# A feed-forward / attention / feed-forward block: one static order behind chunk 0, maxima and projections inside feed-forward chunks, row-tiled scores

### What does this kernel compute?

```python
x = x + 0.5 * ffn(layernorm(x))       # ffn: (gelu(x Wg^T) * (x Wu^T)) Wd^T, hidden 2048
x = x + attention(layernorm(x))       # 16 heads of 16, causal, softmax over keys, then w_out
x = x + 0.5 * ffn(layernorm(x))       # the same ffn weights
```

### What does the change do?

Behind feed-forward chunk 0, a generator `the_order` writes one static list at build time that every engine walks, and the loops over chunks are gone. The chunks come in the order of `MAIN`. Items of three queues are put between the tiles of a feed-forward chunk: the output path of the attention chunk before (`chain`), the projections of the last chunk (`project_in`), and the maxima (`todo`); maxima also go into attention steps. The scores of two heads are two matmuls over 64 rows each, into two banks that one exponential of 2 x 512 columns reads; the mask becomes four small matmuls over 64 rows. The doubled query stacks go. In the feed-forward chunks the high part moves from VectorE to ScalarE and the low part from VectorE to GpSimd. During attention chunks a maxima pair is reduced bank by bank, in feed-forward chunks as one reduction.

```diff
+        MAIN = [("ffn", 1), ("ffn", 2), ("attention", 0), ("ffn", 3), ("attention", 1), ("ffn", 4), ("attention", 2),
+                ("ffn", 5), ("attention", 3), ("ffn", 6), ("ffn", 7)]
         def max_units(c, g):
+            return [(TPC * c + q, hp, CT * part, min(CT, P * (TPC * c + q + 1) - CT * part), part)
+                    for q in range(TPC) for part in range(c + 1) for hp in range(2)]
...
+            def fill_ffn():
+                done = 0
+                while done < 2:
+                    for queue in (chain, project_in, todo):
+                        if queue and start_of(queue[-1]) <= pe + 0.05 and (queue[-1][0] != "max" or dve <= pe + 2.0):
+                            done += queue[-1][0] not in ("negate", "statistics", "rows")
+                            put(queue.pop())
+                            break
+                    else:
+                        return
...
+                        for hp in range(2):
+                            b = 2 * hp
+                            run("rows", 0.03 + w / 2400 + 0.07 * (j >= TPC * c), max(bank_end[b], bank_end[b + 1]))
+                            act = bank_end[b] = bank_end[b + 1] = max(act, pe + LAG) + 0.19 + 2 * w / 1200
+                            exp_end.append(act)
+                            order.append(("scores", t, hp, None))
+                            if hp == 1 and pv_next < t:
+                                pv()
+                            owed = sum(item[1] <= n + 1 for item in todo)
+                            left = 2 * (last_step - t) - hp - 1
+                            fill_attention(bank_end[2 - b], 1.0 if owed > left else 0.0)
...
@@ scalar: exponentials, and the high part in feed-forward chunks
+                    b = 2 * (pair % 2)
+                    act.activation(p_ring[:, pair % 8, :, 0:w],
+                                   ps[:, 512 * b:512 * b + 1024].rearrange("p (a q) -> p a q", a=2)[:, :, 0:w],
+                                   ACT.Exp, scale=EXP_SCALE).then_inc(s_p, 1)
+                act.activation(inter[:, 0, n, :], prod_ring[:, n % 3, :], ACT.Copy).then_inc(s_ihigh, 1)
@@ gpsimd: the low part
+                    pool.tensor_tensor(inter[:, 1, u, :], prod_ring[:, u % 3, :], inter[:, 0, u, :],
+                                       ALU.subtract).then_inc(s_inter, 1)
@@ tensor: maxima and scores
-                            last = pe.matmul(dst, qreg[:, c % 2, h % 2, pair, q0:q0 + P], kreg[:, pair, m:m + w],
-                                             start=True, stop=not 0 <= diag < w)
+                    for a in range(2):
+                        rows = slice(64 * a, 64 * a + 3 * HD)
+                        last = pe.matmul(bank(at[a], w), qreg[c % 2][rows, pair, q0:q0 + P], kreg[rows, pair, k0:k0 + w],
+                                         start=True, stop=part < c)
             def masked(dst, tri):
-                return pe.matmul(dst, tri[:, :], big_id[:, :], start=False, stop=True)
+                for u in range(2):
+                    for a in range(2):
+                        rows = slice(64 * a, 64 * a + 64)
+                        last = pe.matmul(dst[a][:, 64 * u:64 * u + 64], tri[rows, u, :], big_id[rows, :],
+                                         start=False, stop=u == 1)
+                return last
-                last = pe.matmul(dst, kreg[:, pair, P * j:P * j + P], qreg[:, c % 2, h % 2, pair, q0:CT],
-                                 start=True, stop=not diag)
+                dst = [bank(2 * (b % 2) + a, CT - q0) for a in range(2)]
+                for a in range(2):
+                    rows = slice(64 * a, 64 * a + 3 * HD + 2)
+                    last = pe.matmul(dst[a], kreg[rows, pair, P * j:P * j + P], qreg[c % 2][rows, pair, q0:CT],
+                                     start=True, stop=j < TPC * c)
...
+            for (kind, n, u, at), had in zip(order, before):
+                if kind == "gate":
...
+                    gate(n, u)
+                elif kind == "up":
+                    up(n, u)
+                elif kind == "down":
+                    down(n, *u)
+                elif kind == "scores":
+                    scores(n, u, had)
+                elif kind == "pv":
+                    weighted_values(n, had)
+                elif kind in SLOTTED:
+                    planned(kind, n, u, at, had)
```

More of the change, by code:

```diff
@@ L56, in macaron_block @@
         xres = sb("xres", [P, TT * D], f32)
-        yn = sb("yn", [P, TPC, D], f32)
-        xT = sb("xT", [P, 2, 2, KT, CT], f16)
+        xT = [sb(f"xT{k}", [P, 2, KT, CT], f16) for k in range(2)]
         wg = sb("wg", [P, 2, KT, F], f16)
@@ L216, in columns @@
[L216 to L240, removed]
@@ L243, in macaron_block @@
[L243 to L260, removed]
@@ L261, in macaron_block @@
[L261 to L270, removed]
@@ new lines, in macaron_block, with in_two @@
+        order = the_order()
+        slots = [(kind, n, u, at) for kind, n, u, at in order if kind in SLOTTED]
+        written = {(kind, n): k + 1 for k, (kind, n, _, _) in enumerate(slots) if kind != "max"}
+        def in_two(kind, at):
+            return kind == "max" and at not in ((4, 5), (6, 7))
+        freed_at, place, reads, latest = [], {}, 0, {}
+        for kind, n, u, at in slots:
+            freed_at.append(max(latest.get(b, 0) for b in at))
+            for k, b in enumerate(at):
+                latest[b] = reads + (k + 1 if in_two(kind, at) else 1)
+            reads += 2 if in_two(kind, at) else 1
+            if kind != "max":
+                place[kind, n] = reads
@@ new lines, in macaron_block @@
+        before, seen = [], {"pairs": 0, "groups": 0, "downs": TPC, "slots": 0, "low": 0, "projected": 0}
+        for kind, n, u, at in order:
+            before.append(dict(seen))
+            if kind == "scores":
+                seen["pairs"] += 1
+            elif kind == "pv" and u:
+                seen["groups"] += 1
+            elif kind == "down" and u[1] == 3:
+                seen["downs"] += 1
+            elif kind in SLOTTED:
+                seen["slots"] += 1
+                if 4 in at:
+                    seen["low"] = sum(2 if in_two(x[0], x[3]) else 1 for x in slots[:seen["slots"]])
+                if kind == "project":
+                    seen["projected"] = seen["slots"]
@@ L312, in stack_source, with spread @@
                     .rearrange("m (p a d) t -> a d (m p) t", a=2, d=HD)[half]
[L314 to L324, removed]
+            def spread(c):
+                cols = slice(CT * c, CT * (c + 1))
+                sp.wait_ge(s_slot_read, place["qk", c])
+                sp.dma_start(qk_dram[:, :, :, cols].rearrange("s m p t -> p s m t"), qk_flat).then_inc(s_qk_out, 16)
+                if c == 0:
+                    sp.wait_ge(s_ones, 6)
+                sp.wait_ge(s_qk_out, 16 * (c + 1))
                 for half in range(2):
@@ L336, in _ @@
[L336 to L348, removed]
@@ L350, in _ @@
-            for n in range(NGRP):
+                        sp.dma_start(kreg[r:r + HD, :, cols],
+                                     stack_source(c, 2, half, (0, 0, 1)[row])).then_inc(s_kstack[c], 16)
+                if c >= 2:
+                    sp.wait_ge(s_score, 2 * first_step[NG * (c - 1)])
+                for half in range(2):
+                    for row in range(3):
+                        r = 64 * half + HD * row
+                        sp.dma_start(qreg[c % 2][r:r + HD, :, :],
+                                     stack_source(c, 0, half, (0, 1, 0)[row])).then_inc(s_qstack[c], 16)
@@ L357, in _, with store @@
                                  m_rows[16 * a:16 * a + 16, n % 2, :]).then_inc(s_mdma[n % 2], 16)
[L358 to L361, removed]
-            for c in range(NCH):
+            def store(c):
                 sp.wait_ge(s_resid, 1 + TPC * (NCH + c + 1))
@@ L367, in _ @@
                   .then_inc(s_store, 16)
+            for kind, n, u, at in order:
+                if kind == "v":
+                    spread(n)
+                elif kind == "rows":
+                    load_maxima(n)
+                elif kind == "down" and n >= NCH and u == (TPC - 1, 3):
+                    store(n - NCH)
             sp.wait_ge(s_store, 16 * NCH)
@@ new lines, in _ @@
+            for (kind, n, u, at), had in zip(order, before):
+                if kind == "statistics":
+                    normalise(pool, own, n, JOBS[n][0])
+                elif kind == "up":
+                    k = n * NT + u
+                    pool.wait_ge(s_ihigh, k + 1)
+                    if u == NT - 2 and had["projected"]:
+                        pool.wait_ge(s_slot, had["projected"])
+                    pool.tensor_tensor(inter[:, 1, u, :], prod_ring[:, u % 3, :], inter[:, 0, u, :],
+                                       ALU.subtract).then_inc(s_inter, 1)
+                    if n == 1:
+                        constants(u)
@@ L489, in copy_o @@
             c, g = n // NG, n % NG
```

(209 more changed lines are left out.)

623 lines of the change are left out of this document (321 added, 302 removed).

### Where does the old version spend its time?

One profiled execution on the slowest core, in us unless ns is written; L12 is line 12 of the kernel. 1 busy time (PEld: TensorE's weight loads), 2 busy tenths in 40 slices (PEclk: granted clock), 3 DMA queues, 4 the chain that ended last, 5 costly groups with the idle time before them and its releaser, 6 DMA issues.

```text
span 1100.4 us, 16127 instructions
## 1 busy us (share of the span) xinstructions
PE 1028.3 (93%) x6214; PEld 472.8 (43%) x6214; DVE 716.2 (65%) x1138; ACT 447.6 (41%) x859; POOL 111.3 (10%) x140
## 2 busy tenths in 40 slices
PE   3789999999988589999999999999999999999998
PEld 2346545454555244433333323333324454544544
DVE  6975473736547488888887888888803836546362
ACT  2223120202133356565577666677795202112120
POOL 4647110100051000100000000000000100001000
PEclk9889999999999799999999999999999999999999
DMA  7000000000039401000020000000000000000000
GB/s 236 1 0 2 1 1 1 0 0 1 1 71 158 89 11 25 9 1 2 1 31 1 1 1 1 2 1 1 1 1 1 1 1 20 1 19 0 20 1 20
DMA packets 22060, 20.19 MB, mean 18 GB/s; under 512 B 4328, under 2 KB 21736, under 8 KB 21992
## 3 DMA queue, kind: packets, MB, share of 16 engines
q1 hardware_dynamic: 18792, 16.13, 7.5%
q10 hardware_dynamic: 3200, 3.15, 0.9%
HBM read 12.78 MB, written 6.29 MB: 17 GB/s over the span
## 4 chain that ended last, share of the span: by engine, by line
PE 82%; DVE 10%; DMA 4%; issue 1%; POOL 1%; ACT 1%; SPq 1%; DVEq 0%; ACTq 0%; POOLq 0%
PE ps L1081 12%; PE ps L970 10%; PE ps L1045 10%; PE ps L1067 10%; PE ps L934 10%; PE ps L936 10%; PE ps L935 10%; PE ps L971 5%; DVE m_part L846 4%; DMA qk_split<-wreg 3%; PE ps L1054 2%; DVE oT L631 1%; PE ps L928 1%; PE ps L1013 1%; PE ps L919 1%
## 5 line engine op out<-in xcount | busy, mean ns | idle before, releaser
L566 ACT ACTIVATE wreg<-ps 128x512 f32<-128x512 f32 (+3 forms) x640 | 303.9, 536 | 153.0 <-PE ps L1067 78.0
L846 DVE TENSOR_REDUCE m_part<-ps 128x1 f32<-128x1024 f32 (+7 forms) x320 | 326.6, 1060 | 57.1 <-PE ps L1054 28.7
L521 ACT ACTIVATE wreg<-ps,gelu_in 128x512 f32<-128x512 f32 x128 | 88.2, 689 | 357.9 <-PE ps L936 357.9
L1067 PE MATMUL ps<-qreg,kreg 128*128 128x512 f16 (+3 forms) x640 | 181.0, 351 | 14.7 <-DMA qreg<-m_rows 13.0
L718 DVE SCALAR_TENSOR_TENSOR wreg<-ps,kappa,wreg 128x512 f32<-128x512 f32 x128 | 96.0, 750 | 147.0 <-PE ps L936 147.0
L1045 PE MATMUL ps<-kreg,qreg 128*128 128x512 f16 (+3 forms) x640 | 174.8, 350 | 7.8 <-DVE m_part L846 5.6
L970 PE MATMUL ps<-wd,qreg 128*128 128x512 f16 x512 | 166.8, 379 | 0.0
L1081 PE MATMUL ps<-wreg,v 128*17 128x512 f32 (+3 forms) x1280 | 149.8, 534 | 0.8 <-ACT oT L493 0.8
L971 PE MATMUL ps<-wd,qreg 128*128 128x256 f16 x512 | 139.6, 273 | 0.0
L1067 PEld LDWEIGHTS ps<-qreg,kreg 128*128 128x128 f16 x640 | 58.9, 97 | 135.4 <-ACT wreg L566 91.5
L934 PE MATMUL ps<-xT,wg 128*128 128x512 f16 x256 | 98.7, 386 | 2.4 <-issue 2.4
(11 more groups left out here) (133 smaller groups left out, 929.3 us busy)
## 6 DMA issues: line engine op xcount, KB each, us to landing
qk_split<-wreg SPq DMA_DIRECT2D x4, 1024.0 KB, 10.2
kreg<-qk_split SPq DMA_DIRECT2D x24, 128.0 KB, 4.2
qreg<-qk_split SPq DMA_DIRECT2D x24, 128.0 KB, 8.8
xres<-in_L_attn_x ACTq DMA_DIRECT2D x4, 512.0 KB, 8.5
out_x<-xres SPq DMA_DIRECT2D x4, 512.0 KB, 3.0
kreg<-in_L_ffn_up_W_packed ACTq DMA_DIRECT2D x4, 256.0 KB, 6.8
kreg<-in_L_ffn_gate_W_packed SPq DMA_DIRECT2D x4, 256.0 KB, 7.3
kreg<-in_L_ffn_down_W_packed SPq DMA_DIRECT2D x1, 1024.0 KB, 9.7
```

Source lines behind the costliest of these rows:

```text
L521: act.activation(gelu_ring[:, n % 3, :], bank(n % 2), ACT.Gelu_apprx_tanh, scale=gelu_in[:, 0:1]).then_inc(s_gelu, 1)
L566: act.activation(wreg[:, b % 8, 0:CT - q0], bank(score_bank[b], CT - q0), ACT.Exp, scale=EXP_SCALE).then_inc(s_p, 1)
L846: dve.tensor_reduce(m_part[:, r, part, col:col + 8 * (cnt - 1) + 1:8], src, AX.X, ALU.max)\
L1067: last = pe.matmul(dst, kreg[:, pair, P * j:P * j + P], qreg[:, c % 2, h % 2, pair, q0:CT], start=True, stop=not diag)
```

### What were the times without the change?

| | before |
|---|---|
| time, median of 3 runs | 1101.98 us (1101.21 to 1102.24) |
| the profiled execution: time / span | 1102.49 / 1100.4 us |
| PE busy | 1028.3 us (93%), 6214 matmuls |
| DVE busy | 716.2 us (65%) |
| ACT busy | 447.6 us (41%) |
| POOL busy | 111.3 us (10%) |
| chain of waits that ended last | PE 82%, DVE 10%, DMA 4% |
| mean granted TensorE clock | 0.986 of full speed |

### What happened to the run time?

New time over old: 0.9579, so faster.

The changed kernel takes 1055.57 us (median of 4 runs, 1051.81 to 1059.05) against 1102.1 us: a ratio of 0.9579, with a 95% interval from 0.9546 to 0.9612. It is faster by 46.5 us; 982 us was forecast, and 1035 at most.

What follows compares the result with a forecast made beforehand. TensorE was taken to bound every stage touched, with ScalarE bounding attention after the change. 1102 - 140 (attention) - 20 (projection idle) + 60 (moved work, mode changes) gave about 1002; 20 us of seams saved gave 982 us, range 935 to 1035.

Steps and rivals of the forecast that it cites:

- the price of the maxima put into feed-forward chunks: Feed-forward chunks, where TensorE is full: about half of the 320 maxima pairs moved in add an estimated 35 us.
- the two half-row matmuls of a pair run side by side: Attention scores and maxima: eight matmuls take the time of four, so a full step needs 1.94 us of TensorE, not 2.82.
- ScalarE would then bound attention: Attention: the limit passes from TensorE to ScalarE, with 304 us of exponentials, perhaps 285 after joining.
- four exponentials of 536 ns, 2.14 us: Full attention step: ScalarE's need for its exponentials, a little less as two wide ones.
- changes between full and half rows everywhere: Whole kernel: mode changes of TensorE between full and half rows may cost 10 us more.
- attention at 315 us, ScalarE's exponentials and 30 us of bubbles: Attention: perhaps 285 us of exponentials plus bubbles at diagonal steps and group starts, from some 455 us; 140 us gone.
- a lower clock as its upper end: Sparser attention chunks: a lower granted clock of TensorE sets the upper end of the range, 1035 us.
- The seams between chunks: Between chunks: the static order should save an estimated 20 us, taking the forecast from about 1002 to 982.
- The idle around the projections: Around the projections TensorE stands still 18 of 70 us; recovering this idle gives back about 20 us.
- -140 in attention and +20 outside: Forecast's sum: 140 us off attention; outside, 20 off projection idle, 60 added, 20 off seams.
- the other terms outside attention: Outside attention, besides maxima and mode changes: output path some 15 us added, projection idle 20 and seams 20 saved.

### Why was the prediction wrong in size, and what set the time?

The direction was right, the size was not: 982 us forecast (935 to 1035), 1055.6 measured. Two terms of the sum failed most: the price of the maxima put into feed-forward chunks, and the wait for maxima that came too late for the last attention chunk, which the sum didn't hold.

**The main cause of the gain: the two half-row matmuls of a pair run side by side.** The forecast said so, and that ScalarE would then bound attention. With the same order but full-height matmuls, which run one after the other, the kernel took 1121.3 us against 1102.5 for the kernel before: the new order without half rows gains nothing. It shortened attention from 466 to 400 us, but made the feed-forward chunks 83 us longer. Half rows are worth 66 us on top, 57 of them in attention, which came down to 343 us. What half rows would give in the old order was not run, nor what of the 65 us came from joining two exponentials into one. Full steps of attention (two pairs of score matmuls) even beat the estimate, 1.86 us where the forecast had four exponentials of 536 ns, 2.14 us, "a little less as two wide ones": a wide one over two banks takes 0.93 us.

The Trainium skill, TensorEngine Tiling (Array Packing), section PSUM Bottleneck, says that tiling speeds up TensorE but not the reading of PSUM. The trace agrees: in free attention steps ScalarE makes twelve exponentials in 11.15 us without a gap.

**The step that failed most: the price of a maxima pair inside a feed-forward chunk.** A pair is the two half-row matmuls that give the row maxima of two heads. The forecast took the columns of one matmul, 0.22 us, for each of about 160 pairs: 35 us, plus 10 for changes between full and half rows everywhere, an estimate that no row of before bore out. 178 pairs lie there, and with those left out feed-forward chunks 1 to 5 fell from 453 to 369.5 us: 83 us, 0.47 us each. The trace has the reason. Between a gate and an up tile a pair stretches the distance from 0.22 to 0.64 us; with full rows it is 0.65. So a lone pair in a gap of full-height work gains nothing by half rows: two changes of the array's division, about 0.1 us each, eat one matmul's time. The 83 us also hold 14 us in which TensorE stood still in chunks 1 and 2, 12 of them since a maxima matmul waited for the transfer of the stacked query rows; without them a pair cost 0.39 us.

The Trainium skill, TensorEngine Tiling (Array Packing), section Key Properties, says that a change of tiling mode drains TensorE. The 0.64 us agree with it, and with full rows, where nothing changes division, each matmul follows the one before after 0.21 to 0.22 us.

**The second miss: attention at 315 us, ScalarE's exponentials and 30 us of bubbles.** The last chunk took 163 us for 115 us of exponentials. The order left the 64 maxima pairs of its last two head groups to be computed in that chunk. Each such group then began with late reductions, the joining of the maxima, their transpose and their transfer, and ScalarE stood still for 12.7 and 17.4 us; TensorE fell idle and its granted clock with it, to 0.50 from 825 to 840 us and from 875 to 890, to 0.86 over the chunk. The forecast had a lower clock as its upper end, but not this wait. With these 64 pairs left out the chunk took 119 us, 44 less, at a clock of 0.97, and the kernel 1011.0. Only shortening VectorE's reductions there gave 1038.3, so VectorE's speed is a part, not the whole; how much of the 44 us is the pairs' work and how much their lateness was not separated. Without the 44 us attention would be about 299 us, under the forecast.

**The seams between chunks: 20 us forecast, nothing there.** The feed-forward chunks of before ran 63.2 us each with TensorE busy 63.2; a window 69 us long, busy for all its 69 us, already said that there was no idle to save. Of TensorE's 72 us of idle time, 31 lay in chunk 0, 19 around the projections, 18 in attention and 4 at the end. No row stood behind this term.

**The idle around the projections, 20 us forecast.** 19 us of it went, as forecast; the 14 us of idle time in chunks 1 and 2, counted with the maxima above, came in its place.

Together: the forecast was -140 in attention and +20 outside; measured were -123 and +76. Of the 73 us between 982 and 1055.6, the late maxima are 44 and the maxima inside feed-forward chunks 38 (83 for the 45 forecast with the changes between full and half rows); some 18 are the other terms outside attention, the seams above all; attention apart from the late maxima gave 27 more than forecast (466 to 299 us, where 455 to 315 was estimated).

### What carries over to other kernels?

Half-row matmuls pay where they stand together; a lone pair slipped between full-height matmuls pays for two changes, so price a filler by the distance it makes between its neighbours (here 0.42 us, not 0.22). Two pairs in one gap already did better: 0.74 us between the neighbours, against 0.98 with full rows. When a change lifts one engine's bound, look next at who must feed the new bound engine, and when: a chain of small steps that was hidden before (reduce, transpose, transfer) is exposed at every group whose input is made too late (here 3.8 us, behind some 8 us of work still owed). An estimate from these runs: the 64 late pairs put into feed-forward chunks at 0.47 us each, as measured for the 178 pairs there, would cost 30 us and give back the 44 that the kernel gained when they were left out; this was not tried.

### What did the runs show of the hardware that was not expected?

Half-row matmuls one after the other did not bring TensorE's clock back to its upper level. When the two score matmuls of every pair used the same half of the rows, so that they ran in turn, attention chunk 1 began with pauses (TensorE busy 1.76 of 2.90 us, clock 1.00); then the clock fell to its lower level, 1.2 GHz, and stayed there for 106.6 us in which TensorE was busy all the time (granted clock 0.50). Over the four attention chunks it was 0.52 to 0.57; the feed-forward chunks between them ran at 1.00 but for their first microseconds.

In the kernel with half rows side by side the clock fell too behind the pauses at the start of attention chunk 0 (0.50 from 312 to 313 us), but from 315 to 320 us it was 1.00 again. Over the first three attention chunks it was 0.94 to 0.98. With the same matmuls one after the other over all 128 rows it was 1.00 there. When both scores and maxima ran in turn in half the rows, one attention chunk of four kept 1.00, so what decides stays open. In any case a comparison that undoes row tiling by using one half of the array alone measures the clock as well: the kernel took 1307.8 us that way, and 1121.3 over full rows.
